# Head attention: the front five groups ahead, and a half's shift rows in one transfer

## The diff under test

The front of a group runs five groups ahead instead of four (`FA`). The store of the parts keeps its place in the steps (`SA` = 4), as do the QK loads (`LA`) and the maxima (`MA`). The kv load moves from odd to even steps, and the projection of v runs three groups ahead instead of two (`VA`). The shift values are laid out by half first, so that the two shift rows of one half of the heads are placed by one transfer: two transfers per batch, where there were four.

```diff
-FA, LA, MA = 4, 3, 3
+FA, SA, LA, MA, VA = 5, 4, 3, 3, 3
...
-        neg_max = sb("neg_max", [S, H])
-        shift = sb("shift", [S, SHIFT, H], BF16)
+        neg_max = sb("neg_max", [S, HALVES, HH])
+        shift = sb("shift", [S, HALVES, SHIFT, HH], BF16)
...
-                    for i in range(SHIFT):
-                        for half in range(HALVES):
-                            at = half * BASE + ROWS + i
-                            sp.dma_start(QK[p][at:at + 1, 0, :, j * S:j * S + S], turned[i * H + half * HH:i * H + (half + 1) * HH, :]).then_inc(shift_placed[(t.k + MA - 1) % 2], 16)
-                if kv_src is not None and t.k % 2 == 1 and t.has(-2 * FA - 1, 2 * NG - 2 * FA - 5):
+                    for half in range(HALVES):
+                        at = half * BASE + ROWS
+                        sp.dma_start(QK[p][at:at + SHIFT, 0, :, j * S:j * S + S], turned[half * SHIFT * HH:(half + 1) * SHIFT * HH, :]).then_inc(shift_placed[(t.k + MA - 1) % 2], 16)
+                if kv_src is not None and t.k % 2 == 0 and t.has(-2 * FA, 2 * NG - 4 - 2 * FA):
 
-                    p = slot(t, FA + 2)
-                    need(sp, v_made, t.group(1, 3))
+                    p = slot(t, FA + 1)
+                    need(sp, v_made, t.group(1, FA + 2 - RING))
...
-                if t.k % 2 == 1 and t.has(-2 * FA + 1, 2 * NG - 2 * FA - 1):
+                if t.k % 2 == 1 and t.has(-2 * SA + 1, 2 * NG - 2 * SA - 1):
 
-                    p = slot(t, FA)
-                    sp.wait_ge(split_step, t.group(SPLITS, (FA + 1) * SPLITS))
+                    p = slot(t, SA)
+                    sp.wait_ge(split_step, t.group(SPLITS, (SA + 1) * SPLITS))
...
-                    nc.vector.tensor_copy(shift[:, 0, :], neg_max[:]).then_inc(shift_hi, 1)
+                    nc.vector.tensor_copy(shift[:, :, 0, :], neg_max[:]).then_inc(shift_hi, 1)
...
-                    need(act, shift_placed[q], t.group(64, 64))
+                    need(act, shift_placed[q], t.group(32, 32))
...
-                if t.k % 2 == 1 and t.has(-3, 2 * NG - 5):
+                if t.k % 2 == 1 and t.has(1 - 2 * VA, 2 * NG - 1 - 2 * VA):
...
-                p = slot(t, 2)
+                p = slot(t, VA)
...
-                nc.tensor.transpose(ps_shiftT, shift[:].rearrange("q i h -> q (i h)"), identb[:]).then_inc(shiftT_made, 1)
+                nc.tensor.transpose(ps_shiftT, shift[:].rearrange("q a i h -> q (a i h)"), identb[:]).then_inc(shiftT_made, 1)
```

More of the change, by code:

```diff
@@ L405, in emit @@
                     apart(sp, t, turns_sp)
-                    for i in range(SHIFT):
-                        for half in range(HALVES):
-                            at = half * BASE + ROWS + i
-                            sp.dma_start(QK[p][at:at + 1, 0, :, j * S:j * S + S], turned[i * H + half * HH:i * H + (half + 1) * HH, :]).then_inc(shift_placed[(t.k + MA - 1) % 2], 16)
-                if kv_src is not None and t.k % 2 == 1 and t.has(-2 * FA - 1, 2 * NG - 2 * FA - 5):
-                    p = slot(t, FA + 2)
-                    need(sp, v_made, t.group(1, 3))
+                    for half in range(HALVES):
[4 more added lines that the diff above has]
+                    need(sp, v_made, t.group(1, FA + 2 - RING))
                     apart(sp, t, turns_sp)
-                    need(sp, qk_made, t.group(1, 3))
+                    need(sp, qk_made, t.group(1, FA + 2 - RING))
                     apart(sp, t, turns_sp)
-                    sp.dma_start(kvT[p][:], kv_src[:, bass.ds(t.group(GT, (FA + 2) * GT), GT)]).then_inc(kv_loaded[p], 16)
-                if t.k % 2 == 1 and t.has(-2 * FA + 1, 2 * NG - 2 * FA - 1):
-                    p = slot(t, FA)
-                    sp.wait_ge(split_step, t.group(SPLITS, (FA + 1) * SPLITS))
+                    sp.dma_start(kvT[p][:], kv_src[:, bass.ds(t.group(GT, (FA + 1) * GT), GT)]).then_inc(kv_loaded[p], 16)
+                if t.k % 2 == 1 and t.has(-2 * SA + 1, 2 * NG - 2 * SA - 1):
+                    p = slot(t, SA)
+                    sp.wait_ge(split_step, t.group(SPLITS, (SA + 1) * SPLITS))
                     apart(sp, t, turns_sp)
-                    need(sp, qk_placed[p], t.turn(96, 0, 2 * FA))
+                    need(sp, qk_placed[p], t.turn(96, 0, 2 * SA))
                     apart(sp, t, turns_sp)
@@ L519, in maxima @@
                         need(dve, shift_ready, t.batch(1, MA))
-                    nc.vector.tensor_reduce(neg_max[:, HU * u:HU * u + HU], ps_max[:, u % 2, :].rearrange("q (h k) -> q h k", h=HU),
+                    half, heads = heads_of(u)
+                    nc.vector.tensor_reduce(neg_max[:, half, heads.start:heads.stop], ps_max[:, u % 2, :].rearrange("q (h k) -> q h k", h=HU),
                                             AX.X, ALU.max, negate=True).then_inc(max_taken, 1)
@@ L545, in emit @@
                     need(dve, shiftT_made, t.batch(1, MA))
-                    nc.vector.tensor_copy(shift[:, 0, :], neg_max[:]).then_inc(shift_hi, 1)
+                    nc.vector.tensor_copy(shift[:, :, 0, :], neg_max[:]).then_inc(shift_hi, 1)
                     dve.wait_ge(shift_hi, t.batch(1, MA + 1))
-                    nc.vector.tensor_tensor(shift[:, 1, :], neg_max[:], shift[:, 0, :], ALU.subtract).then_inc(shift_ready, 1)
+                    nc.vector.tensor_tensor(shift[:, :, 1, :], neg_max[:], shift[:, :, 0, :], ALU.subtract).then_inc(shift_ready, 1)
                 if t.has(2, B + 1):
@@ L601, in emit @@
                     exp_unit(t, 3)
-                if t.k % 2 == 1 and t.has(-3, 2 * NG - 5):
-                    if t.k == -3:
+                if t.k % 2 == 1 and t.has(1 - 2 * VA, 2 * NG - 1 - 2 * VA):
+                    if t.k == 1 - 2 * VA:
                         act.wait_ge(v_filled, RING)
-                    act.wait_ge(v_made, t.group(1, 3))
+                    act.wait_ge(v_made, t.group(1, VA + 1))
                     need(act, pv_done, t.batch(UNITS, -UNITS))
-                    nc.scalar.copy(V[slot(t, 2)][:, :, :, 0:HD], ps_xv[:, 1, :].rearrange("s (j h d) -> s j h d", j=G, d=HD)).then_inc(v_ready, 1)
+                    nc.scalar.copy(V[slot(t, VA)][:, :, :, 0:HD], ps_xv[:, 1, :].rearrange("s (j h d) -> s j h d", j=G, d=HD)).then_inc(v_ready, 1)
                 if prev:
@@ L634, in scores @@
                     if u == 0:
-                        pe.wait_ge(shift_placed[t.k % 2], t.group(64, 64))
+                        pe.wait_ge(shift_placed[t.k % 2], t.group(32, 32))
                     need(pe, exp_done, t.batch(UNITS, u - 1))
@@ L674, in transpose_x @@
                 pe.wait_ge(xn_ready, t.group(1, FA + 1))
-                need(pe, v_ready, t.group(1, 2))
+                need(pe, v_ready, t.group(1, VA))
                 for j in range(G):
@@ L750, in emit @@
                         project_qk(t)
-                if not even and t.has(-3, 2 * NG - 5):
+                if not even and t.has(1 - 2 * VA, 2 * NG - 1 - 2 * VA):
                     project_v(t)
```

## What the kernel has to compute

```python
x = x + self_attention(layernorm(x))            # L0, 16 heads of 8, no mask
x = x + cross_attention(layernorm(x), ctx)      # L0, 16 heads of 8, no mask
x = x + experts(layernorm(x))
x = x + shared_head_attention(layernorm(x))     # L1, 4 heads of 64
x = x + cross_attention(layernorm(x), ctx, mask)  # L1, 16 heads of 8, masked
x = x + experts(layernorm(x))

# each of the three attentions with 16 heads, on x of (32 batches, 128 tokens, 128)
q, k, v = xn @ Wq + bq, kv @ Wk + bk, kv @ Wv + bv       # kv is xn or ctx
p = softmax(q @ k.T * scale)                             # per batch and head, fp32
x = x + (p @ v) @ Wo + bo
```

## The kernel as it stood

| | |
|---|---|
| median of 3 runs | 1516.1 us (1502.15 to 1517.27) |
| the profiled execution's own time | 1497.17 us |
| its span in the profile | 1495.4 us |
| TensorE matmul busy | 1213.2 us (81%) |
| VectorE busy | 996.2 us (67%) |
| ScalarE busy | 773.2 us (52%) |
| GpSimd busy | 584.8 us (39%) |
| mean granted TensorE clock | 0.881 of full speed |
| first and last exponent matmul, self stage | 61.2 and 264.4 us |
| shift transfers, count | 128 in the self stage, 256 in the two cross stages |

### Its profile

One profiled execution on the slowest core, in us unless ns is written; L12 is line 12 of the kernel. 1 busy time (PEld: TensorE's weight loads), 2 busy tenths in 40 slices (PEclk: granted clock), 3 DMA queues, 4 the chain that ended last, 5 costly groups with the idle time before them and its releaser, 6 DMA issues. The chain is left out here.

```text
span 1495.4 us, 34436 instructions
## 1 busy us (share of the span) xinstructions
PE 1213.2 (81%) x10660; PEld 854.6 (57%) x10660; DVE 996.2 (67%) x2154; ACT 773.2 (52%) x1714; POOL 584.8 (39%) x679
## 2 busy tenths in 40 slices
PE   2678858467877857999999978996599998956996
PEld 1455535245554555777777756775245554555774
DVE  5566746346667556888888866776356666455996
ACT  1356636235656624555555536774145565624773
POOL 6343420524446343555555550000543443042543
PEclk9988979659999858999999989998589999957998
DMA  3544432485555003111111000000554444005451
GB/s 95 114 90 95 96 72 50 106 174 121 102 99 117 19 1 120 58 57 57 56 56 56 0 1 1 1 0 16 107 106 96 101 94 93 12 1 174 150 189 56
DMA packets 90265, 112.51 MB, mean 75 GB/s; under 512 B 14372, under 2 KB 71204, under 8 KB 90148
## 3 DMA queue, kind: packets, MB, share of 16 engines
q1 hardware_dynamic: 90148, 111.04, 31.2%
HBM read 88.19 MB, written 22.02 MB: 74 GB/s over the span
## 5 line engine op out<-in xcount | busy, mean ns | idle before, releaser
L520 DVE TENSOR_REDUCE cross_neg_max<-cross_ps_max 128x4 f32<-128x512 f32 x256 | 174.4, 688 | 138.4 <-PE cross_ps_max L648 136.4
L1270 POOL TENSOR_TENSOR experts_shared_out<-experts_act_out,experts_share 128x512 f32<-128x512 f32 x136 | 188.5, 1387 | 149.6 <-ACT experts_act_out L1343 122.2
L1311 DVE TENSOR_TENSOR experts_hidden_lo<-experts_hidden,experts_hidden_hi 128x512 fp32r<-128x512 f32 x184 | 206.1, 1120 | 0.2
L565 ACT ACTIVATE cross_E<-cross_ps_exp 128x512 f32<-128x512 f32 x256 | 151.0, 600 | 94.6 <-PE cross_ps_pv L669 58.2
L1349 ACT CAST experts_hidden_hi<-experts_hidden 128x512 fp32r<-128x512 f32 x216 | 134.0, 620 | 98.8 <-DVE experts_hidden L1297 70.7
L1343 ACT ACTIVATE experts_act_out<-experts_ps_gate 128x512 f32<-128x512 f32 x216 | 129.0, 597 | 75.1 <-PE experts_ps_gate L1373 72.9
L229 POOL TENSOR_TENSOR norm_rstd<-norm_var_eps,norm_minus_half 128x4 f32<-128x4 f32 (+2 forms) x18 | 36.8, 2064 | 283.4 <-DVE norm_var_eps L224 283.4
L648 PE MATMUL cross_ps_max<-QK 48*128 48x128 bf16 x1024 | 111.3, 237 | 43.1 <-DMA QK<-cross_shiftT 31.9
L648 PEld LDWEIGHTS cross_ps_max<-QK 48*128 48x128 bf16 x1024 | 63.2, 101 | 126.4 <-issue 97.6
L520 DVE TENSOR_REDUCE self_neg_max<-self_ps_max 128x4 f32<-128x512 f32 x128 | 85.8, 686 | 72.7 <-PE self_ps_max L648 71.4
L1297 DVE TENSOR_TENSOR experts_hidden<-experts_shared_out,experts_ps_up 128x512 f32<-128x512 f32 x136 | 92.2, 678 | 46.1 <-POOL experts_shared_out L1270 29.5
(11 more groups left out here) (217 smaller groups left out, 2962.2 us busy)
## 6 DMA issues: line engine op xcount, KB each, us to landing
experts_share<-experts_cT_dram SPq DMA_DIRECT2D x8, 2304.0 KB, 9.1
experts_share<-experts_cT_dram SPq DMA_DIRECT2D x8, 2048.0 KB, 9.0
cross_qk_parts<-cross_parts SPq DMA_DIRECT2D x32, 384.0 KB, 3.0
QK<-cross_qk_parts SPq DMA_DIRECT2D x64, 192.0 KB
QK<-cross_qk_parts SPq DMA_DIRECT2D x64, 128.0 KB
self_qk_parts<-self_parts SPq DMA_DIRECT2D x16, 384.0 KB, 2.8
QK<-self_qk_parts SPq DMA_DIRECT2D x32, 192.0 KB
QK<-self_qk_parts SPq DMA_DIRECT2D x32, 128.0 KB
```

The costliest lines, as they stand in the source:

```text
L520: nc.vector.tensor_reduce(neg_max[:, HU * u:HU * u + HU], ps_max[:, u % 2, :].rearrange("q (h k) -> q h k", h=HU), AX.X, ALU.max, negate=T ...
L565: nc.scalar.activation(E[:, half, heads.start:heads.stop, :], ps_exp[:, u % 2, :].rearrange("k (h q) -> k h q", h=HU), ACT.Exp, scale=scal ...
L1270: nc.gpsimd.tensor_tensor(as_group(shared_out[c % 2][:]), as_group(act_out[b][:]), share[t.k % 2][:, :, row, :], ALU.mult).then_inc(weight ...
L1311: nc.vector.tensor_tensor(hidden_lo[b][:], hidden[b][:], hidden_hi[b][:].bitcast(F32), ALU.subtract).then_inc(lo_dve, 1)
```

## On the chip

New time over old: 0.9579, so faster.

| | before | after |
|---|---|---|
| median | 1513.27 us (4 runs, 1502.15 to 1517.27) | 1447.8 us (4 runs, 1444.78 to 1451.23) |
| ratio, with its 95% interval | | 0.9579 [0.9522, 0.9637] |
| profiled execution's own time | 1497.17 us | 1451.23 us |
| its span in the profile | 1495.4 us | 1449.4 us |
| self stage, from the first exponent on ScalarE to the last one's start | 202.8 us | 177.4 us |

The kernel is 4.2% faster. The profiled execution of before lies under its timed runs, so the stages of the two traces account for 46 us where the medians show 65.

A forecast was written before the change was run, and what follows sets the result against it. SyncE's transfer queue was taken as the bound, TensorE after the change. A gain of 63 us over three stages, less 9 us at their starts, was put at about 60 us net, giving 1454 us, between 1422 and 1490.

The forecast's parts named there:

- The transfer queue bounds the kernel where the change acts: SyncE's transfer queue, not an arithmetic engine, is the bound; it fills the 13.35 us of a first-cross-stage pair.
- 3.0 us of issuing goes per pair, if two rows cost what one costs: SyncE's queue: four shift transfers instead of eight, 0.75 us each, save about 3.0 us per pair of batches.
- The rival: SyncE's shift transfers: two rows cost twice one, only the store's wait goes, the longer start cancels it; 1520 us, no own chance.
- The wait for the split goes, most of 1.8 us: SyncE's store: GpSimd's split is a group old with the front five ahead, removing most of 1.8 us per pair.
- TensorE becomes the bound, 11 us a pair: With the queue's cycle at about 8.6 us, TensorE limits a pair: about 10.4 us plus loop turns and hand-overs.
- the clock: TensorE's matmuls after a stall, now at a lower clock, could add some gain; no size given.
- 1.5 us is gained on some 14 pairs in each of three stages: Pairs taking 12 to 13.3 us fall to 11 us in all three stages, 63 us in total.
- Its check against 74 us of waits: The 63 us gain was said to fit TensorE's 74 us of shift-row waits, less those at starts and behind the bias transfer.
- One more front costs 3 us at each start: Ahead of each stage's first batch, GpSimd's splits run one after another, which may cost 3 us a stage, 9 in all.
- the step from there to 60: Whole kernel: the net gain was put at about 60 us, some of it noise of the time before.

## Afterwards

### Why the time came out within the forecast, and which steps did not hold

The forecast was 1454 us, and 1447.8 us was measured, a ratio of 0.9579 [0.9522, 0.9637] to before (median 1513.27 us).

**The main cause.** At an even step SyncE's program had the shift rows behind the six QK loads, and those behind the landing of the store, which itself waited for GpSimd's split or for its turn in the queue. TensorE waited for those rows. The change shortens this chain at both ends: it halves the shift transfers ahead of the store, and it has the split ready earlier. The waits of TensorE's matmuls and weight loads for shift rows fell from 92.3 to 41.1 us. The strongest evidence is the kernel before with only the order turned, shift rows first: with the same four transfers per batch and the same front it took 1433.0 us, 0.9539 of before on its chip, where the changed kernel had 0.9614. The waits for shift rows were 22.3 us there. About a quarter of its gain, 18 of 67 us between the traces, came ahead of the stages' first exponents, where the change gains almost nothing; in the self stage the first exponent came at 56.0 us, where it came at 61.9 before and 61.2 after the change. Within the stages the two kernels are about even: 173.5, 192.1 and 197.4 us with the order turned, 177.4, 190.7 and 198.9 with the change, 202.8, 200.6 and 209.0 before.

**"The transfer queue bounds the kernel where the change acts": held, and was incomplete.** The forecast added up the queue's cycle, the store's landing in it, and took every microsecond of the sum for as good as another: 3.0 us less would have brought 13.35 us to 10.4, under TensorE's 11. With the transfers merged alone, eight issues became four and SyncE had time to spare, and yet TensorE's matmuls and weight loads still waited 68.5 us for shift rows, against 92.3 before and 41.1 with both parts; the kernel took 1476.43 us. A pair's loads came every 12.3 us in the first cross stage, against 12.9 before and 10.8 with both parts. What stood ahead of the rows mattered, a wait of 3.0 us for the landing and 2.3 us of loads, and not the sum alone. The Trainium skill, "DMA: Bandwidth & Descriptors", section "Anatomy of one DMA — SWDGE (gpsimd) path", states, for transfers that GpSimd issues, a fixed cost of about 2.0 us, most of it the time until the last byte's write is confirmed. The store here is issued by SyncE; in the trace its issue takes 0.40 us and its loads start 3.0 us after that issue began, and no run here shows how these 3.0 us divide.

**"3.0 us of issuing goes per pair, if two rows cost what one costs": the term held.** A two-row transfer takes 0.611 us to issue and a one-row one 0.635 us (medians), so four instead of eight take 2.6 us less. The 0.75 us that the forecast took for one transfer held gaps between them. The rival, in which two rows cost twice one, is out.

**"The wait for the split goes, most of 1.8 us": held, but the terms do not add.** With the front moved alone the kernel took 1490.36 us (0.9916), with the merge alone 1476.43 us (0.9809); both together, on another chip and against runs of before that lay within 1 us of theirs, had 0.9614 [0.9581, 0.9647], where the product is 0.973. Each part alone leaves the other's limit: with the merge alone the store left 2.1 us after the odd batch's last instruction had started, since the split was late; with the front alone it left when a full queue came to it; with both it leaves 0.2 us ahead of that instruction. These are single pairs of the first cross stage.

**"TensorE becomes the bound, 11 us a pair": held in two stages.** The loads of q and k came every 10.2 us in the self stage and every 10.8 us in the first cross stage. In 80 us of the first cross stage TensorE was busy for 74.9 us after the change and for 64.5 us before. In the self stage it was busy for 34.9 of 40 us after and 35.2 before, but at a granted clock of 1.00 where it had been 0.89: there a part of the gain is the clock, which the forecast had named without a number.

**"1.5 us is gained on some 14 pairs in each of three stages": this step failed.** That would be 21 us a stage. The self stage gained 25.4 us and each cross stage 10, for two reasons. In the masked stage TensorE was at its limit before: 117.4 of 120 us busy between 1120 and 1240 us, a pair every 13.4 us before and 13.0 after, and only 7.3 us of waits for shift rows in the whole stage. The forecast had taken the first cross stage for both. Its check against 74 us of waits did not hold either: those are the self stage's 42.5 and the first cross stage's 31.9 us, and without the bias transfer's 12.8 and the two starts' 5.8 and 8.7 they are 47 us, not 63. In the first cross stage the start gained 5.0 us and eight steady pairs 16.9, but from the loads of the fourteenth group to the last exponent it took 80.8 us instead of 68.9. Behind its last split GpSimd makes the low parts of weights, 5.05 us each, and VectorE's shift instructions of 0.17 us took 4.75 and 4.96 us beside them, 3.9 us more than the same two lost before. The other 8 us go with the granted clock, which was 0.50 from 444 us to the stage's end and had been 0.83 to 1.00 over the last 30 us before the change. It fell right behind an idle time of 1.95 us; another execution of the changed kernel shows the same fall, behind 2.2 us of idle time. The cause is not settled. With those subtractions cut into pieces the stage took 170.1 us instead of 190.7, and the kernel 1427.62 us (0.9508 [0.9461, 0.9555]). The Trainium skill, "SBUF — State Buffer", section "Who interferes with whom", says that whichever of VectorE and GpSimd issues first gets the port pair that they share for its whole instruction and blocks the other, and that a VectorE cast can contend so in a two-port mode, and a VectorE instruction with two SBUF inputs against GpSimd's reads. The trace agrees: the cast and the subtraction of two SBUF tiles both ended within 0.1 us of the GpSimd instruction that they had met, and with pieces of 0.69 us the longest took 0.79 us.

**"One more front costs 3 us at each start": did not show.** The self stage's first exponent came at 61.2 us, after 61.9 before. From the self stage's last exponent to the first one of the next stage it is 55.0 us before and 53.9 after.

**Why the total was close.** It is in part luck. Too much was expected of the cross stages and too little of the self stage, where 2.6 us a pair came off. The forecast's 63 us less 9 for the starts are 54, and the step from there to 60 had no number behind it. The two traces differ by 46 us, of which the three stages give 45. The medians differ by 65 us, so part of the agreement is the spread of the times before, 1502 to 1517 us, and not the sum; on a second chip the change gained 59.5 us, 1503.49 to 1443.95.

Still open is why with the merge alone it takes 6.2 us from the first issue of the shift rows behind the QK loads to TensorE's start in the pair looked at (392.19 to 398.38 us). Whether they queue behind the loads' data was not isolated: turning the order takes away both that and the wait for the store.

### What to carry to other kernels

In an in-order transfer queue, look at what each small, urgent transfer stands behind before counting or shrinking the transfers: moving it ahead of a wait that it does not need took 4.6% off the time here with no other change. Two cuts on one chain can be worth more together than apart, so an undone half says little about the other. Before a gain seen in one stage is multiplied by the number of stages, look in each of them for the waits that it is to remove. When an engine becomes free earlier, ask what it starts then and whom that meets, and cut long GpSimd instructions into pieces where VectorE's small ones are on the path.

### What the runs showed of the hardware

- A GpSimd subtraction of 128x2304 (5.05 us) held up VectorE's cast of 128x16, which took 4.75 us, and the next one of 5.03 us its subtraction, which took 4.96 us. They had started 0.33 and 0.11 us before VectorE's. VectorE got in between two GpSimd instructions that followed each other without a gap. With nine pieces in place of one instruction GpSimd took 6.21 us instead of 5.05 us, and VectorE's longest shift instruction took 0.79 us.
- The granted TensorE clock was 1.00 over 400 to 442 us of the first cross stage with the pieces, and 0.50 (the 1.2 GHz level) over 444 to 484 us of the changed kernel, where TensorE had stood idle for 1.95 us just before. A batch there took 6.6 to 7.9 us, where one shortly before, at 0.99, had taken 4.35.
- Two transfers issued by ScalarE kept it from executing for 1.30 us. With two of each batch's four shift transfers issued so, the kernel took 29 us longer although the waits for shift rows fell by 60.7 us.
